# Cross-attention and routed feed-forward layer: four fifths of the routed rows in blocks of 512 with the gate/up weights as the stationary operand

**Profiler page.** One profiled execution on the slowest core, in us unless ns is written; L12 is line 12 of the kernel. 1 busy time (PEld: TensorE's weight loads), 2 busy tenths in 40 slices (PEclk: granted clock), 3 DMA queues, 4 the chain that ended last, 5 costly groups with the idle time before them and its releaser, 6 DMA issues.

```text
span 911.1 us, 22238 instructions
## 1 busy us (share of the span) xinstructions
PE 879.6 (97%) x6661; PEld 787.6 (86%) x6662; DVE 582.1 (64%) x1294; ACT 473.9 (52%) x1794; POOL 477.7 (52%) x654
## 2 busy tenths in 40 slices
PE   8788999999999999999999999999999999999995
PEld 7566788878888899999989999999999999999995
DVE  5899899989988589778644444444444444444442
ACT  3999999999998345665532222222222222222221
POOL 5686767667646334675334444444444444444442
PEclk9999999999999999999999999999999999999998
DMA  7125223223212213422512222222222222222222
GB/s 211 40 78 171 66 87 102 88 69 108 76 49 94 94 39 130 133 67 90 154 35 41 35 45 35 40 40 40 41 35 45 35 41 40 40 40 36 45 35 24
DMA packets 56864, 61.74 MB, mean 68 GB/s; under 512 B 15642, under 2 KB 45183, under 8 KB 56799
## 3 DMA queue, kind: packets, MB, share of 16 engines
q1 hardware_dynamic: 42871, 43.15, 15.2%
q0 software_dynamic: 12864, 17.57, 12.3%
q10 hardware_dynamic: 1064, 0.21, 0.1%
HBM read 34.78 MB, written 25.82 MB: 67 GB/s over the span
## 4 chain that ended last, share of the span: by engine, by line
PE 84%; ACT 6%; DVE 5%; issue 2%; DMA 1%; POOL 0%; DVEq 0%; SPq 0%; POOLq 0%; ACTq 0%
PE p_s L346 28%; PE p_t L356 13%; PE p_f L2424 8%; PE p_f L370 5%; ACT prob L1238 4%; PE p_f L2469 4%; PE p_s L2424 4%; PE p_t L2355 3%; PE p_m L2382 3%; PE p_s L2341 3%; PE p_m L2370 2%; PE p_m L2322 2%; PE p_s L2469 2%; PE p_t L360 2%; PE p_m L331 2%
## 5 line engine op out<-in xcount | busy, mean ns | idle before, releaser
L211 POOL DMA_INDIRECT out_rows<-yout,add_at x67 | 107.2, 1600 | 195.7 <-DVE yout L289 192.9
L1238 ACT ACTIVATE prob<-p_s,negmax 128x77 f32<-128x77 f32 x512 | 162.1, 379 | 7.2 <-DVE negmax L1750 7.0
L296 DVE TENSOR_TENSOR hid<-p_s,sil 128x688 f32<-128x688 f32 x67 | 58.6, 875 | 163.2 <-ACT sil L249 163.2
L249 ACT ACTIVATE sil<-p_s 128x688 f32<-128x688 f32 x67 | 50.0, 746 | 193.6 <-PE p_s L346 193.6
L1238 ACT ACTIVATION_READ_ACCUMULATOR prob<-p_s,negmax 128x1 f32 x512 | 130.9, 261 | 0.0
L346 PE MATMUL p_s<-wgu_hi,fxT_hi 128*128 x402 | 110.7, 384 | 0.0
L882 POOL TENSOR_TENSOR prob<-prob,rinv 128x616 f32<-128x616 f32 x64 | 78.5, 1237 | 61.3 <-DVE rinv L1757 61.3
L346 PE MATMUL p_s<-wgu_lo,fxT_hi 128*128 x402 | 105.5, 371 | 0.0
L346 PE MATMUL p_s<-wgu_hi,fxT_lo 128*128 x402 | 105.5, 370 | 0.0
L260 ACT ACTIVATE hT_hi<-p_f 128x512 fp32r<-128x512 f32 x66 | 39.6, 600 | 122.6 <-PE p_f L370 122.6
L356 PE MATMUL p_t<-wd_hi,hT_hi 128*128 x330 | 98.3, 298 | 0.0
(11 more groups left out here) (287 smaller groups left out, 2446.4 us busy)
## 6 DMA issues: line engine op xcount, KB each, us to landing
xr<-in_x SPq DMA_DIRECT2D x16, 256.0 KB, 3.0
x_scratch<-xr SPq DMA_DIRECT2D x16, 256.0 KB, 2.7
xn_scratch<-xn SPq DMA_DIRECT2D x16, 256.0 KB, 2.1
xt_scratch<-xnT SPq DMA_DIRECT2D x16, 256.0 KB, 2.7
xin<-xt_scratch SPq DMA_DIRECT2D x16, 256.0 KB, 3.6
x1in<-x_scratch SPq DMA_DIRECT2D x16, 256.0 KB, 3.4
out_rows<-syout SPq DMA_DIRECT2D x16, 256.0 KB, 2.3
raw<-in_L_ffn_ed SPq DMA_DIRECT2D x4, 688.0 KB, 4.3
```

Source lines behind the costliest of these rows:

```text
L211: pool.indirect_dma_start(out, bass.IndirectOffsetOnAxis(add_at[k][:, :], 0), yout[k][:, :], None, compute_op=ALU.add).then_inc(s_add, 16)
L249: act.activation(sil[:, :], p_gu[:, 0:FF], ACT.Silu).then_inc(s_sil, 1)
L296: nc.vector.tensor_tensor(hid[:, 0:FF], p_gu[:, FF:2 * FF], sil[:, :], ALU.mult).then_inc(s_hid, 1)
L1238: last = act.activation(prob[n % 2][t][:, m * PW + h * SK:m * PW + (h + 1) * SK], p_s[:, 2 * t + h // 4, col:col + SK], ACT.Exp, bias=negm ...
```

**Timings so far.**

- median of three runs: 911.87 us (911.81 to 911.90)
- span of the profiled execution: 911.1 us
- TensorE matmul busy: 879.6 us, 97% of the span
- VectorE busy: 582.1 us, 64%
- ScalarE busy: 473.9 us, 52%
- GpSimd busy: 477.7 us, 52%
- granted TensorE clock: 0.9 of full speed or more in each of the first 39 of 40 slices

**Reference program.**

```python
# x: 4 x 1024 rows of 256; 4 experts, 688 hidden values, 2 experts for each row
x = x + tanh(g_xattn) * cross_attention(layernorm(x), ctx)      # 16 heads, 77 keys
xf = layernorm(x).reshape(4096, 256)
scores = softmax(xf @ gate_w.T)
topk_w, topk_idx = top_k(scores, 2)
topk_w = topk_w / (topk_w.sum(-1, keepdims=True) + 1e-20)
comb = sum(one_hot(topk_idx, 4) * topk_w[..., None], axis=1)
y_exp = einsum('enh,ne->nh', (silu(xf @ eg[e].T) * (xf @ eu[e].T)) @ ed[e].T, comb)
y = y_exp + (silu(xf @ sg.T) * (xf @ su.T)) @ sd.T
out = x + tanh(g_ffn) * y
```

**Modification.** Pairs of row and expert now go first into 13 blocks of 512 rows, each of one expert; what is left of each expert fills 15 tiles of 128, which go through the old loop after the blocks. In a block the hidden values are made in six chunks of up to 128 (five of 128, 128, 128, 128 and 112, and a last one of 64 whose gate and up columns share one matmul). For each chunk ScalarE and VectorE copy the expert's gate and up columns, high and low parts, to one of three ring buffers; these are the stationary operand, and the 512 transposed rows move. The hidden values so come out with the hidden index on the partitions, and no transposes of them are made in the blocks. Down of a chunk comes two chunks behind its gate/up, for four groups of 128 rows in two PSUM banks. The last chunk's low part is stored beside its high part, as before, and the cut between the last two chunks moves from 640 to 624 in blocks and tiles alike. The blocks are written out step by step, not as a loop. The routing arithmetic finds the whole blocks of each expert, and the positions of the rest behind them.

```diff
--- before.py
+++ after.py
@@ -47,6 +47,14 @@
 NS = (N * TOPK + E * (P - 1)) // P
+BT = 4
+WIDE = BT * P
+NB = (N * TOPK - E * (WIDE - 1) + WIDE - 1) // WIDE
+AFTER = NB * BT
+SM = NS - AFTER
+NX = NB + SM
+CUT = FF - P // 2
 PASSES = ((0, 0), (0, 1), (1, 0))
...
-    (s_xT, s_xhi, s_xlo, s_gu, s_sil, s_hid, s_hT, s_hhi, s_hlo, s_y, s_yo, s_pad,
-     s_get_at, s_add_at, s_add) = (sem("f" + n) for n in names)
+    names = "s_xT s_xhi s_xlo s_gu s_sil s_hid s_hT s_hhi s_hlo s_y s_yo s_get_at s_add_at".split()
+    (s_xT, s_xhi, s_xlo, s_gu, s_sil, s_hid, s_hT, s_hhi, s_hlo, s_y, s_yo,
+     s_get_at, s_add_at) = (sem("f" + n) for n in names)
...
         def step(j, k):
-            last = isinstance(j, int) and j == NS - 1
+            last = isinstance(j, int) and j == SM - 1
             dve.wait_ge(s_sil, j + 1)
             wait(dve, s_hT, j)
-            nc.vector.tensor_tensor(hid[:, 0:FF], p_gu[:, FF:2 * FF], sil[:, :], ALU.mult).then_inc(s_hid, 1)
-            nc.vector.tensor_tensor(hid[:, (FC - 1) * P + LO_AT:(FC - 1) * P + LO_AT + FT],
-                                    p_gu[:, 2 * FF - FT:2 * FF], sil[:, FF - FT:FF], ALU.mult).then_inc(s_dup, 1)
-            first = isinstance(j, int) and j == 0
-            if first:
-                down_low(0)
+            full = (FC - 1) * P
+            nc.vector.tensor_tensor(hid[:, 0:full], p_gu[:, FF:FF + full], sil[:, 0:full], ALU.mult).then_inc(s_hid, 1)
...
             for c in range(FC - 1):
+                r = min(P, CUT - c * P)
                 for q, (a, b) in enumerate(PASSES):
-                    nc.tensor.matmul(p_y[:, 0:H], hT[a][:, c, :], wd[b][:, bass.ds(e * FC + c, 1), :],
+                    nc.tensor.matmul(p_y[:, 0:H], hT[a][0:r, c, :], wd[b][0:r, bass.ds(e * FC + c, 1), :],
                                      start=(c == 0 and q == 0), stop=False)
...
-    return {"gathers": gathers, "x_high": x_high, "x_low": x_low, "pad": pad, "rows_T": rows_T, "gpsimd": on_gpsimd,
+    return {"gathers": gathers, "x_high": x_high, "x_low": x_low, "rows_T": rows_T, "gpsimd": on_gpsimd,
             "scalar": on_scalar, "vector": on_vector, "tensor": on_tensor}
+def big_tiles(nc, v, m, place, banks):
+    ident, wgu, wd, expert_of, slots, slot_id = (v[k] for k in (
+        "ident", "wgu", "wd", "expert_of", "slots", "slot_id"))
+    xn_d, out = v["xn_d"], v["out"]
+    p_x, p_gu, p_y = banks
+    (s_rows, s_xT, s_xhi, s_xlo, s_whi, s_wlo, s_gu, s_sil, s_hid, s_hhi, s_hlo, s_last, s_y, s_yo, s_add,
+     s_turn) = (m[k] for k in (
+         "s_rows s_xT s_xhi s_xlo s_whi s_wlo s_gu s_sil s_hid s_hhi s_hlo s_last s_y s_yo s_add s_turn").split())
+    sb = Home(nc, *place["ring"]).sb
+    xin = sb("big_xin", [P, BT, H])
+    fxT = [[sb(f"big_fxT0_{s}", [P, KC, WIDE], f32r) for s in ("hi", "lo")]]
+    sb = Home(nc, *place["raw"]).sb
+    fxT.append([sb(f"big_fxT1_{s}", [P, KC, WIDE], f32r) for s in ("hi", "lo")])
+    sb = Home(nc, *place["th"]).sb
+    sil = [sb(f"big_sil{k}", [P, WIDE]) for k in range(2)]
+    hT = [[sb(f"big_hT{k}_{s}", [P, WIDE], f32r) for s in ("hi", "lo")] for k in range(3)]
+    hid = [sb(f"big_hid{k}", [P, WIDE]) for k in range(2)]
+    yout = Home(nc, *place["yout"]).sb("big_yout", [P, BT, H])
+    homes = [Home(nc, *place["xns"]), Home(nc, *place["xin"])]
+    wst = [[homes[k // 2].sb(f"big_w{k}_{s}", [P, KC, 2 * P], f32r) for s in ("hi", "lo")] for k in range(3)]
+    def height(c):
+        return min(P, CUT - c * P) if c < FC - 1 else FF - CUT
+    def first_column(c):
+        return c * P if c < FC - 1 else CUT
+    def rows_done(j, c=KC - 1):
+        return NU + KC * j + c + 1
+    def chunks_done(n):
+        return FC * NU + n
+    def weights_done(n):
+        return m["weights"] + n
+    def copied(tile, c):
+        if c < FC - 1:
+            return tile[:, :, 0:2 * P].rearrange("p k (j i) -> p k j i", j=2)[:, :, :, 0:height(c)]
+        return tile[:, :, 0:P].rearrange("p k (j i) -> p k j i", j=2)
+    def of_expert(part, e, c):
+        w = wgu[part][:, bass.ds(e * KC, KC), :].rearrange("p k (j i) -> p k j i", j=2)
+        return w[:, :, :, first_column(c):first_column(c) + height(c)]
+    def column(j, t):
+        return slice(j * BT + t, j * BT + t + 1)
+    def settle(eng):
+        eng.sem_inc(s_turn, 1)
+    def on_gpsimd(pool):
+        def gather(j):
+            if j > 0:
+                pool.wait_ge(s_xT, rows_done(j - 1))
+            settle(pool)
+            for t in range(BT):
+                pool.indirect_dma_start(xin[:, t, :], None, v["xn_d"],
+                                        bass.IndirectOffsetOnAxis(slot_id[:, column(j, t)], 0)).then_inc(s_rows, 16)
+        def add(j, t):
+            pool.wait_ge(s_yo, NU + 2 * j + t // 2 + 1)
+            if t == 0 and j > 0:
+                pool.wait_ge(s_add, 16 * BT * j)
+            settle(pool)
+            pool.indirect_dma_start(out, bass.IndirectOffsetOnAxis(slot_id[:, column(j, t)], 0),
+                                    yout[:, t, :], None, compute_op=ALU.add).then_inc(s_add, 16)
+        return gather, add
+    def on_scalar(act):
+        held = [act.alloc_register(f"act_expert{k}") for k in range(2)]
+        def hold(j):
+            act.reg_load(held[j % 2], expert_of[0:1, j:j + 1])
+        def x_hi(j, c):
+            act.wait_ge(s_xT, rows_done(j, c))
+            act.activation(fxT[j % 2][0][:, c, :], p_x[c][:, :], ACT.Copy).then_inc(s_xhi, 1)
+        def weights_hi(n):
+            j, c = divmod(n, FC)
+            if n >= 3:
+                act.wait_ge(s_gu, chunks_done(n - 2))
+            e = act.snap(held[j % 2], min_val=0, max_val=E - 1)
+            act.activation(copied(wst[n % 3][0], c), of_expert(0, e, c), ACT.Copy).then_inc(s_whi, 1)
+        def silu(n):
+            c = n % FC
+            act.wait_ge(s_gu, chunks_done(n + 1))
+            if n >= 2:
+                act.wait_ge(s_hid, chunks_done(n - 1))
+            r = height(c)
+            act.activation(sil[n % 2][0:r, :], p_gu[c % 2][0][0:r, :], ACT.Silu).then_inc(s_sil, 1)
+        def h_hi(n):
+            act.wait_ge(s_hid, chunks_done(n + 1))
+            r = height(n % FC)
+            act.activation(hT[n % 3][0][0:r, :], hid[n % 2][0:r, :], ACT.Copy).then_inc(s_hhi, 1)
+        return hold, x_hi, weights_hi, silu, h_hi
+    def on_vector(dve):
+        held = [dve.alloc_register(f"dve_expert{k}") for k in range(2)]
+        def hold(j):
+            dve.reg_load(held[j % 2], expert_of[0:1, j:j + 1])
+        def x_lo(j, c):
+            dve.wait_ge(s_xhi, rows_done(j, c))
+            nc.vector.tensor_tensor(fxT[j % 2][1][:, c, :], p_x[c][:, :], fxT[j % 2][0][:, c, :],
+                                    ALU.subtract).then_inc(s_xlo, 1)
+        def weights_lo(n):
+            j, c = divmod(n, FC)
+            if n >= 3:
+                dve.wait_ge(s_gu, chunks_done(n - 2))
+            e = dve.snap(held[j % 2], min_val=0, max_val=E - 1)
+            nc.vector.tensor_copy(copied(wst[n % 3][1], c), of_expert(1, e, c)).then_inc(s_wlo, 1)
+        def inner(n):
+            c = n % FC
+            r = height(c)
+            up = p_gu[c % 2][1][0:r, :] if c < FC - 1 else p_gu[c % 2][0][r:2 * r, :]
+            dve.wait_ge(s_sil, chunks_done(n + 1))
+            nc.vector.tensor_tensor(hid[n % 2][0:r, :], up, sil[n % 2][0:r, :], ALU.mult).then_inc(s_hid, 1)
+        def h_lo(n):
+            j, c = divmod(n, FC)
+            r = height(c)
+            dve.wait_ge(s_hhi, chunks_done(n + 1))
+            if c < FC - 1:
+                nc.vector.tensor_tensor(hT[n % 3][1][0:r, :], hid[n % 2][0:r, :], hT[n % 3][0][0:r, :],
+                                        ALU.subtract).then_inc(s_hlo, 1)
+            else:
+                nc.vector.tensor_tensor(hT[n % 3][0][r:2 * r, :], hid[n % 2][0:r, :], hT[n % 3][0][0:r, :],
+                                        ALU.subtract).then_inc(s_last, 1)
+        def result(j, t):
+            dve.wait_ge(s_y, NU + 2 * j + t // 2 + 1)
+            if t == 0 and j > 0:
+                dve.wait_ge(s_add, 16 * BT * j)
+            last = nc.vector.tensor_scalar(yout[:, t, :], p_y[t // 2][:, t % 2 * H:(t % 2 + 1) * H],
+                                           slots[:, column(j, t)], None, ALU.mult)
+            if t % 2:
+                last.then_inc(s_yo, 1)
+        return hold, x_lo, weights_lo, inner, h_lo, result
+    def on_tensor(pe):
+        held = [pe.alloc_register(f"pe_expert{k}") for k in range(2)]
+        def hold(j):
+            pe.reg_load(held[j % 2], expert_of[0:1, j:j + 1])
+        def x_T(j):
+            pe.wait_ge(s_rows, 16 * BT * (j + 1))
+            if j > 0:
+                pe.wait_ge(s_xlo, rows_done(j - 1))
+            for c in range(KC):
+                for t in range(BT):
+                    last = nc.tensor.transpose(p_x[c][:, t * P:(t + 1) * P], xin[:, t, c * P:(c + 1) * P], ident[:, :])
+                last.then_inc(s_xT, 1)
+        def gate_up(j, c):
+            n = FC * j + c
```

(246 more changed lines are left out.)

137 lines of the change are left out of this document (74 added, 63 removed).

**After the run.** The edit saved 2.3% of the run time.

| | before | after |
|---|---|---|
| median of four runs | 911.84 us (911.36 to 911.90) | 890.96 us (890.04 to 891.95) |
| span of the profiled execution | 911.1 us | 890.2 us |

The changed kernel takes 0.977 of the time (95% interval 0.9758 to 0.9782): 20.9 us less. The forecast was 885 us. In the two later sessions in which the experiments ran, the kernel before took 912.13 and 912.69 us, so times of different sessions can be compared only to about 1 us.

What follows compares the result with a forecast made beforehand. The prediction took TensorE to bound the routed stage: 912 us, less 31 for the blocks, plus 4 for first copies, first small tile and routing arithmetic, gives 885 us, range 874 to 899.

Steps and rivals of the forecast that it cites:

- 24.3 us a block: Routed stage, block of 512 rows on TensorE: about 24.3 us against 26.6 us; 13 blocks save 30 us, perhaps more.
- A group of six transposes: Hidden-row transposes on TensorE, 52 of 67 tiles: 0.58 us a tile disappear, 2.3 us a block.
- Gate/up: Gate/up of a block on TensorE: 66 matmuls with 33,792 columns, 14.1 + 1.4 = 15.4 us, against 15.3 us before.
- starts, 20 ns each: Gate/up of four old tiles: columns at 2.4 GHz take 13.8 us, and 1.5 us go with 72 starts.
- Down of 68 matmuls: Down of a block on TensorE: keeps its 68 matmuls of 256 columns, 8.4 us.
- The row transposes of a block: Transposes of the gathered rows on TensorE: 0.5 us a block.
- the copies stay hidden: Weight copies in the blocks: ScalarE about 12 us and VectorE about 15 us a block, under 24 us, so hidden.
- The tight wait: Next block's first down chunk needs four results drained: about 3.6 us of chain against 3.7 us of gate/up.
- the feared 3 us for each block: Slower case: copies, results and hidden pieces queue on VectorE, every block waits some 3 us, 922 us; slower 0.05.
- the longer routing arithmetic: Routing arithmetic ahead of the routed stage: longer, costing about 1 us.
- the way from the blocks to the small tiles: First small tile has no filler, so the 0.65 us wait for the hidden product grows by some 2 us.
- The way to the first block: Weight copies ahead of the first block: cost about 1 us.

**Why the prediction was right about the blocks and 6 us too hopeful about the rest.**

The main cause of the 20.9 us is that 52 of the 67 tiles no longer transpose their hidden values on TensorE. TensorE is the limit of the routed stage: with blocks of 512 rows it takes 24.08 us for a block without an idle moment, where four tiles of the old loop took 26.56 us. With groups of six transposes put back into 12 blocks, a block took 26.78 us again and the kernel 925.4 us. That is the part of the forecast that held, in sign and nearly in size: it had 24.3 us a block and 31 us for all of them. The 13 blocks save 13 x 2.48 = 32.2 us, of which the transposes of the last down weights, in the first block, take back 1.2 us.

Some of the terms behind the 24.3 us were off and cancelled, so that its closeness is in part luck.

- A group of six transposes was put at 0.58 us, the window between the first transpose and the next matmul. Put back in the blocks it cost 0.67 us, since the matmul behind it holds TensorE for 0.21 us instead of 0.12. The change of kind is a cost of both sides of the group, and the window showed one side. With a single transpose left in the old loop, each of the five left out came to 0.07 us, so that some 0.25 us of the 0.67 us would be the change of kind; this is worked out and was not measured by itself.
- Gate/up was put at 15.4 us a block (its two parts, 14.1 and 1.4 us, make 15.5) and is 66 x 0.2333 = 15.4 us, but for another reason than given. The forecast said that what lay above 2.4 GHz were starts, 20 ns each. Matmuls of 512 columns start every 233 ns, 20 ns above 512 / 2.4 = 213 ns, and those of 256 every 117 ns, only 10 ns above. With each gate/up matmul made as two halves, a block took 24.64 us, 8.5 ns for each added matmul with its weight load. So part of the excess goes with the columns, and fewer, longer matmuls win less than was assumed. Here the six fewer starts and the 2% more columns nearly cancel either way.
- Down of 68 matmuls was put at 8.4 us and took 68 x 0.117 = 7.96 us. In the old loop its first matmul in each tile follows a transpose and holds TensorE for 0.20 us instead of 0.12; in the blocks that is rare.
- The row transposes of a block were put at 0.5 us and took 0.80 us, which takes back most of what down gave.

That the copies stay hidden was right: ScalarE worked 11.2 us and VectorE 12.9 us of each block (forecast 12 and 15; a weight copy on VectorE took 0.43 us, not the 0.69 us assumed), and TensorE waited for a copy once, 0.16 us at the very first chunk. The tight wait of the next block's first down for the four drained results never showed either, so the feared 3 us for each block did not come (added to the forecast of 885 us they would have given 924 us, not 922).

The step that failed is the longer routing arithmetic on VectorE, put at 1 us without a row behind it. It cost 5.5 us. VectorE is busy for 64% of the whole span, but in the ten microseconds where the arithmetic stands it was already busy for 8.9 of 10 us in the kernel before. The 15 added operations, mostly on four columns, make the two stretches of arithmetic 4.1 us longer, and TensorE waits for the products behind them for 1.2 and 2.6 us. After the second wait the granted clock is 0.51 for the 2.8 us from 357.3 us on, which is the lower level of 1.2 GHz, and that loses another 1.4 us. With only as many operations added to the old kernel it took 917.4 us, 5.3 us more. With the second half of them spread between later products the changed kernel took 891.1 us, as before: two waits of nearly the same sum, 3.7 us, came 6 to 9 us later.

A part of the length goes with GpSimd, for which the forecast had no term. An operation on four columns lasts 0.17 us as a rule, but one of them took 1.29 us, as long as an operation of GpSimd that began 0.03 us ahead of it; with the arithmetic spread, where it began 0.08 us ahead of GpSimd's, the same operation took 0.17 us. Two more, of 0.65 and 0.86 us, ended 0.03 and 0.16 us after one of GpSimd. The kernel before has such operations as well (one of 1.21 us), and what they add to the 5.5 us was not measured.

The second miss is the way from the blocks to the small tiles, put at 2 us. The wait for the hidden product was forecast to grow by 2 us and grew from 0.65 to 1.57 us, less than half of that. Not foreseen was GpSimd's order: four adds of the last block, 1.55 us each and 0.3 us apart, stand ahead of the gather of the third small tile, TensorE waits 2.15 us for it, and the clock then falls to 0.50 for 2.6 us. With that gather issued ahead of the adds the kernel took 887.6 us, 3.3 us less. For the same work the end is 6.7 us dearer than in the kernel before; the two waits of 1.57 and 2.15 us and the 1.3 us of the lower clock are 5.0 us of it, and the rest was not traced.

The way to the first block was put at 1 us for the copies and cost 1.3 us, but not by the copies: they made TensorE wait 0.16 us, while eight row transposes instead of two took 0.7 us more and a wait inside the routing grew from 0.74 to 1.15 us.

The distance to the forecast is then 4.5 us for the arithmetic, 0.3 us on the way to the first block and 2.6 us behind the blocks (4.6 us instead of 2 in the same count that has 31.0 us for the blocks), against a start of the run that was 1.3 us shorter. That start is taken for chance: the change does not touch the work ahead of the routing arithmetic, and over the eight profiled executions the first operation of the arithmetic begins between 344.1 and 347.0 us, in those built on the old kernel (344.2 to 347.0) as in those built on the changed one (344.1 to 346.1).

**What to carry to other kernels.**

When a product's result is needed transposed, make the weights the stationary operand, if the rows are many enough to share one expert's weights: TensorE then saves the transposes and the change to them and back, at the price of copies on engines with room. Look for that room in the stretch where the new work will stand, not in the share of the span: fifteen small chained operations, 4.1 us together, on an engine that was 89% busy there cost 5.5 us, because behind the wait of 2.6 us TensorE lost a further 1.4 us by the granted clock (and 1.3 us behind the wait of 2.15 us for the gather). And where two loops meet, follow the order of each queue over the seam; one gather behind four stores cost 3.3 us.

**What the runs showed of the hardware.**

A matmul column took 0.456 ns at a granted clock of 1.00 in widths of 256 (down, 117 ns) and 512 (gate/up, 233 ns) alike, 9% above the 0.417 ns of 2.4 GHz; gate/up made in halves of 256 took 0.24 us for two, 121 ns each. The Trainium skill, "TensorE: Matmul & The Clock Gate", section "Back-to-back issue gap", gives N / 2.4 + 2.5 ns for a matmul by itself, which is 216 ns for 512 columns, and 131 ns for 512 columns in a stream of weight loads and matmuls. The measured 233 ns is above both and decides here; why they differ was not tested.

A weight load of 112 columns took 175 ns and one of 128 columns 188 ns, while one of 112 partitions and 128 columns took 188 ns as well. The same page says in "LDWEIGHTS (loading the stationary operand)" that columns count and not the contraction rows, and the trace agrees, though an eighth fewer columns took only 7% less:

```profile
L619 PEld LDWEIGHTS p_s<-big_fxT_hi,big_w_hi 128*112 128x112 f32 x52 | 9.1, 175 | 2.1
L619 PEld LDWEIGHTS p_s<-big_fxT_hi,big_w_hi 128*128 128x128 f32 x234 | 44.0, 188 | 8.1 <-issue 0.3
L636 PEld LDWEIGHTS p_f<-wd_hi,big_hT_hi 112*128 112x128 f32 x52 | 9.8, 188 | 0.6
```

With one transpose for each tile in the old loop, an idle time of 0.33 us that no engine ends appeared once in two steps, which is once in each turn of the hardware loop. With six transposes it did not show: taking work off the fullest engine can uncover what its queue used to hide. That it is the loop's return is inferred from its period.
